# A hybrid transformer layer on eight cores: GpSimd takes a quarter of each normalised tile, and the scale of the next tile is prepared early

## What was changed

GpSimd makes the bias, and normalises columns 3072 to 4095 of each tile; ScalarE normalises columns 0 to 3071 in two instructions of 2048 and 1024. ScalarE makes the scale of tile n+1 between its two evictions of tile n. VectorE keeps the statistics, its evictions, and the negated mean of the eight own tiles, which now stands in an order of its own. The load of a tile's second half waits for GpSimd too (`s_pq`), and so does the last group of transposes. Of the 32 mask blocks two are loaded; GpSimd makes the other 30 from the second of them, two after each of tiles 15 to 29. GpSimd issues its DMAs between tiles.

```diff
@@ -532,6 +534,7 @@
             sp.dma_start(xt[:, n % 3, 0:2048], src[:, 0:2048]).then_inc(d_x[n % 3], 16)
             if n >= 3:
                 sp.wait_ge(s_ap, 2 * (n - 2))
+                sp.wait_ge(s_pq, n - 2)
             sp.dma_start(xt[:, n % 3, 2048:4096], src[:, 2048:4096]).then_inc(d_x2[n % 3], 16)
         def load_slice(k):
             st, cb, w4 = k // 32, (k // 4) % 8, k % 4
@@ -635,17 +638,46 @@
             g.dma_start(wq_bf[slot_of(k)][:].rearrange("p c n -> p (c n)"), wq[k]
                         ).then_inc(d_wq[slot_of(k)], 16)
 
-        g.wait_ge(s_st, 4)
-        for k in range(6):
-            load_quarter(k)
-        g.wait_ge(s_st, 14)
-        g.dma_start(mask[:], dmask[:]).then_inc(d_mask, 16)
-        g.wait_ge(s_st, 17)
-        g.dma_start(wrpp_bf[:].rearrange("p c n -> p (c n)"), wrppt[:]).then_inc(d_wrpp, 16)
-        g.dma_start(bias_bf_d[:], biasb[:]).then_inc(d_pcs, 16)
-        for k in range(6, 8):
-            g.wait_ge(s_fq, k - 5)
-            load_quarter(k)
+        def tile_bias(n):
+            g.wait_ge(s_r, n + 1)
+            g.tensor_scalar(mbcol[:, n % 2:n % 2 + 1], bnst[:, n % 2, 0:1],
+                            rcol[:, n % 2:n % 2 + 1], -1.0, ALU.mult, ALU.mult
+                            ).then_inc(s_mb, 1)
+
+        def apply_quarter(n):
+            g.wait_ge(s_mb, n + 1)
+            if n >= 2:
+                g.wait_ge(s_tr, 4 * (n - 1))
+            g.tensor_scalar(ln_bf[:, n % 2, 3072:4096], xt[:, n % 3, 3072:4096],
+                            rcol[:, n % 2:n % 2 + 1], mbcol[:, n % 2:n % 2 + 1],
+                            ALU.mult, ALU.add).then_inc(s_pq, 1)
+
+        for n in range(NX):
+            tile_bias(n)
+            apply_quarter(n)
+            if n == 2:
+                for k in range(6):
+                    load_quarter(k)
+            if n == 12:
+                g.dma_start(mask[:, 0:256], dmask[:]).then_inc(d_mask, 16)
+            if n == 13:
+                g.dma_start(wrpp_bf[:].rearrange("p c n -> p (c n)"), wrppt[:]
+                            ).then_inc(d_wrpp, 16)
+                g.dma_start(bias_bf_d[:], biasb[:]).then_inc(d_pcs, 16)
+            if n == 16 or n == 19:
+                k = 6 + (n - 16) // 3
+                g.wait_ge(s_fq, k - 5)
+                load_quarter(k)
+            if n == 29:
+                pass
+            if n >= 15 and n < 30:
+                if n == 15:
+                    g.wait_ge(d_mask, 16)
+                for b in range(2 * n - 28, 2 * n - 26):
+                    ins = g.tensor_scalar(mask[:, 128 * b:128 * (b + 1)], mask[:, 128:256],
+                                          1.0, -128.0 * (b - 1), ALU.mult, ALU.add)
+                if n == 29:
+                    ins.then_inc(s_mk, 1)
 
         g.wait_ge(s_kv, NX)
         for k in range(8, 8 + RING):
@@ -750,6 +782,8 @@
                 if fg % 2 == 0:
 
                     pe.wait_ge(s_ap, 2 * n + fg // 2 + 1)
+                if fg == 3:
+                    pe.wait_ge(s_pq, n + 1)
                 if n >= 1:
                     if fg % 2 == 0:
                         pe.wait_ge(s_ea, 2 * (n - 1) + fg // 2 + 1)
@@ -1088,6 +1122,8 @@
 
         def tile_scale(n):
             act.wait_ge(s_st, n + 1)
+            if n >= 2:
+                act.wait_ge(s_pq, n - 1)
             act.activation(rcol[:, n % 2:n % 2 + 1], bnst[:, n % 2, 1:2], AF.Ln,
                            bias=eps1[:]).then_inc(s_ln, 1)
             act.wait_ge(s_ln, n + 1)
@@ -1099,8 +1135,8 @@
             if n >= 2:
                 act.wait_ge(s_tr, 4 * (n - 1))
             for k in range(2):
-                act.activation(ln_bf[:, n % 2, 2048 * k:2048 * (k + 1)],
-                               xt[:, n % 3, 2048 * k:2048 * (k + 1)], AF.Identity,
+                c0, c1 = 2048 * k, 2048 + 1024 * k
+                act.activation(ln_bf[:, n % 2, c0:c1], xt[:, n % 3, c0:c1], AF.Identity,
                                bias=mbcol[:, n % 2:n % 2 + 1],
                                scale=rcol[:, n % 2:n % 2 + 1]).then_inc(s_ap, 1)
 
@@ -1108,6 +1144,8 @@
             if n >= NT + 2:
                 act.wait_ge(s_kv, n - 1)
             for fg in (0, 2):
+                if fg == 2 and n + 1 < NX:
+                    tile_scale(n + 1)
                 act.wait_ge(s_tr, 4 * n + fg + 1)
                 dst = lnT_own[:, 8 * fg:8 * fg + 8, 128 * n:128 * (n + 1)] if n < NT else \
                     lnTk[:, n % 2, 8 * fg:8 * fg + 8, :]
@@ -1129,9 +1167,9 @@
                                AF.Identity,
                                scale=1.0 / (SLOPES[h] * math.sqrt(HD))).then_inc(s_qe, 1)
 
+        tile_scale(0)
         for n in range(NX + 1):
             if n < NX:
-                tile_scale(n)
                 tile_apply(n)
             if 1 <= n <= NX:
                 evict_keys_values(n - 1)
@@ -1384,16 +1422,14 @@
                 ins = v.bn_stats(bn6[:, n % 2, g8, :], xt[:, n % 3, 512 * g8:512 * (g8 + 1)])
             ins.then_inc(s_bn, 1)
             v.wait_ge(s_bn, n + 1)
+            if n >= 2:
+                v.wait_ge(s_mb, n - 1)
             v.bn_aggr(bnst[:, n % 2, :], bn6[:, n % 2, :, :]).then_inc(s_st, 1)
 
-        def tile_bias(n):
-            v.wait_ge(s_r, n + 1)
-            v.tensor_scalar(mbcol[:, n % 2:n % 2 + 1], bnst[:, n % 2, 0:1],
-                            rcol[:, n % 2:n % 2 + 1], -1.0, ALU.mult, ALU.mult
-                            ).then_inc(s_mb, 1)
-            if n < NT:
-                v.tensor_scalar(nm0[:, n:n + 1], bnst[:, n % 2, 0:1], -1.0, 0.0,
-                                ALU.mult, ALU.add).then_inc(s_nm, 1)
+        def own_mean(n):
+            v.wait_ge(s_st, n + 1)
+            v.tensor_scalar(nm0[:, n:n + 1], bnst[:, n % 2, 0:1], -1.0, 0.0,
+                            ALU.mult, ALU.add).then_inc(s_nm, 1)
 
         def evict_odd(n):
             if n >= NT + 2:
@@ -1409,10 +1445,11 @@
                 tile_stats(n)
             if n >= 1:
                 evict_odd(n - 1)
-            if n < NX:
-                tile_bias(n)
+            if n < NT:
+                own_mean(n)
 
         v.wait_ge(d_mask, 16)
+        v.wait_ge(s_mk, 1)
 
         def evict_pairs(n):
             h = JOBS[n][0]
@@ -1832,8 +1869,8 @@
         valid = np.ones((128, 32), dtype=np.float32)
         valid[:, :3 - j] = 0.0
 
-        dm = np.empty((128, MB, 128), dtype=np.float32)
-        for bl in range(MB):
+        dm = np.empty((128, 2, 128), dtype=np.float32)
+        for bl in range(2):
             dist = prow - pcol - 128 * bl
             dm[:, bl, :] = np.where(dist <= 0, dist, -60000.0)
         in_maps.append({
```

More of the change, by code:

```diff
@@ L260, in build_program @@
     wbr = nc.dram_tensor("wbr", [128, 8192], F32, kind="ExternalInput").ap()
-    dmask = nc.dram_tensor("dmask", [128, MB * 128], F32, kind="ExternalInput").ap()
+    dmask = nc.dram_tensor("dmask", [128, 256], F32, kind="ExternalInput").ap()
     y = nc.dram_tensor("y", [T, D], F32, kind="ExternalOutput").ap()
@@ L416, in build_program @@
     d_mask = sem("d_mask")
+    s_mk = sem("s_mk")
+    s_pq = sem("s_pq")
     d_wrpp = sem("d_wrpp")
@@ L1843 @@
             "wrppt": wrppt, "basespp": basespp, "gate": gate, "wbr": wbr, "valid": valid,
-            "dmask": dm.reshape(128, MB * 128),
+            "dmask": dm.reshape(128, 256),
         })
```

## The computation

```python
x = x + attn(_layernorm(x), Wqkv, Wo)        # _layernorm(x) = (x - m) / sqrt(v + eps), over 4096 columns
qkv = hidden_states @ Wqkv                    # 32 query heads of 128, one key head, one value head
scores = einsum('bqhd,bkd->bhqk', q, k) * scale
scores = where(pos_k <= pos_q, scores + slopes[h] * (pos_k - pos_q), NEG_INF)
probs = softmax(scores); attn = einsum('bhqk,bkd->bqhd', probs, v)
```

## Where the time went without the edit

| what | value |
|---|---|
| median of 3 runs | 2333.66 us |
| profiled execution, its own time | 2330.92 us |
| span of the slowest core (core 4) | 2329.3 us |
| spans of the 8 cores | 2307.6 to 2329.3 us |
| TensorE busy | 2142.5 us (92%) |
| VectorE busy | 1559.5 us (67%) |
| ScalarE busy | 1154.1 us (50%) |
| GpSimd busy | 139.0 us (6%) |
| HBM read and written | 491.19 MB and 144.71 MB |

### One profiled run, no edit

One profiled execution on the slowest core, in us unless ns is written; L12 is line 12 of the kernel. 1 busy time (PEld: TensorE's weight loads), 2 busy tenths in 40 slices (PEclk: granted clock), 3 DMA queues, 4 the chain that ended last, 5 costly groups with the idle time before them and its releaser, 6 DMA issues.

```text
span 2329.3 us, 48891 instructions; the slowest of 8 cores (2307.6 to 2329.3 us)
## 1 busy us (share of the span) xinstructions
PE 2142.5 (92%) x17991; PEld 1307.3 (56%) x18272; DVE 1559.5 (67%) x3057; ACT 1154.1 (50%) x1568; POOL 139.0 (6%) x241
## 2 busy tenths in 40 slices
PE   4789899999999999999899999999899999999775
PEld 3778655666777677777554444445444444444332
DVE  5888544567777677777410028898588856887287
ACT  4889633455666566666432232356424652343340
POOL 0000111111111111100000000000000000000100
PEclk8999999999999999999999999999999999999887
DMA  9999698899999999999867777698867968678566
GB/s 262 311 298 302 133 131 117 120 124 119 119 123 119 120 118 120 121 112 111 202 191 217 219 224 248 186 303 268 266 212 232 299 221 272 217 235 263 202 245 266
DMA packets 177831, 463.75 MB, mean 199 GB/s; under 512 B 11616, under 2 KB 11776, under 8 KB 165376
## 3 DMA queue, kind: packets, MB, share of 16 engines
q0 software_dynamic: 58336, 164.85, 44.6%
q1 hardware_dynamic: 119264, 295.77, 40.6%
HBM read 491.19 MB, written 144.71 MB: 273 GB/s over the span
## 4 chain that ended last, share of the span: by engine, by line
PE 69%; DVE 14%; DMA 7%; issue 5%; ACT 4%; SPq 0%; DVEq 0%; ACTq 0%; POOLq 0%
PE psm L897 31%; PE psq L795 17%; PE pss L820 7%; PE pv L836 7%; DVE bn L1384 4%; DVE probs L1435 2%; DMA xt<-xk 2%; PE psy L1015 2%; PE psD L999 1%; DMA wsl<-wo_bf_d 1%; PE psF L921 1%; DMA wkv_bf<-wkv 1%; DMA wsl<-wbt_bf_d 1%; ACT q_bf L1128 1%; DVE Tb L1586 1%
## 5 line engine op out<-in xcount | busy, mean ns | idle before, releaser
L897 PE MATMUL psm<-wsl,actT 128*128 128x512 bf16 x3984 | 913.8, 381 | 16.0 <-DMA wsl<-wo_bf_d 5.0
L1435 DVE TENSOR_TENSOR probs<-pss,mask 128x1024 f32<-128x1024 f32 (+6 forms) x585 | 534.2, 939 | 188.1 <-PE pss L820 163.8
L897 PEld LDWEIGHTS psm<-wsl,actT 128*128 128x128 bf16 x4096 | 389.9, 98 | 458.9 <-issue 28.7
L1150 ACT ACTIVATE probsT<-probs 128x1024 bf16<-128x1024 f32 (+1 forms) x436 | 454.7, 1047 | 366.9 <-DVE probs L1435 358.9
L795 PE MATMUL psq<-lnT_own,wq_bf 128*128 128x512 bf16 x1883 | 474.1, 381 | 13.4 <-DMA wq_bf<-wq 3.1
L836 PEld LDWEIGHTS pv<-vt,probsT 128*128 128x128 bf16 x3446 | 228.8, 98 | 110.3 <-issue 25.8
L836 PE MATMUL pv<-vt,probsT 128*128 128x129 bf16 x3446 | 269.8, 221 | 19.2 <-ACT probsT L1150 8.2
L1448 DVE TENSOR_TENSOR xs<-psm,xs 128x512 f32<-128x512 f32 x128 | 87.5, 687 | 296.8 <-PE psm L897 196.5
L1166 ACT ACTIVATE xb<-xs,nm 128x512 bf16<-128x512 f32 x128 | 92.1, 720 | 377.5 <-DVE xs L1448 377.3
L820 PE MATMUL pss<-q_bf,kfm 128*128 128x128 bf16 x3446 | 264.8, 219 | 13.1 <-ACT q_bf L1128 7.8
L795 PEld LDWEIGHTS psq<-lnT_own,wq_bf 128*128 128x128 bf16 x2048 | 184.8, 98 | 158.0 <-issue 8.8
(11 more groups left out here) (167 smaller groups left out, 1654.6 us busy)
## 6 DMA issues: line engine op xcount, KB each, us to landing
wsl<-wo_bf_d SPq DMA_DIRECT2D x64, 1024.0 KB, 7.8
wsl<-wbt_bf_d SPq DMA_DIRECT2D x64, 1024.0 KB, 8.8
xt<-xk SPq DMA_DIRECT2D x48, 1024.0 KB, 8.1
wq_bf<-wq POOLq DMA_DIRECT2D x128, 256.0 KB, 9.0
wo_bf_d<-wo POOLq DMA_DIRECT2D x32, 1024.0 KB, 12.3
wbt_bf_d<-wbt POOLq DMA_DIRECT2D x32, 1024.0 KB, 15.7
x_d<-xs SPq DMA_DIRECT2D x128, 256.0 KB, 9.3
xbuf<-x_d POOLq DMA_DIRECT2D x12, 2048.0 KB, 13.1
```

Source lines behind the costliest of these rows:

```text
L897: ins = pe.matmul(psm[t][:], actT[st % 2][:, f, 128 * t:128 * (t + 1)], wsl[k % 4][:, ff, :], start=(f == 0), stop=(f == NF - 1 and st < 2))
L1150: act.activation(probsT[:, n % 3, 0:w], probs[:, n % 2, 0:w], AF.Exp, scale=SLOPES[h]).then_inc(s_ex, 1)
L1435: ins = v.tensor_tensor(probs[:, n % 2, 128 * pos:128 * (pos + cnt)], pss[n % 2][:, 128 * pos:128 * (pos + cnt)], mask[:, 128 * b:128 * (b ...
```

## Timing with the edit

The kernel now needs 1.0% less time.

| | before | with the change |
|---|---|---|
| median | 2338.69 us (5 runs) | 2312.75 us (5 runs) |
| ratio, 95% interval | | 0.9900 [0.9885, 0.9915] |
| profiled execution, its own time | 2330.92 us | 2312.75 us |
| span of the slowest core | 2329.3 us | 2311.2 us |
| first exponential of the attention stage starts, mean of 8 cores | 274.4 us | 258.0 us |

The kernel is 1.0% faster, about 23 us (20 to 27 by the interval). The medians hold one disturbed run each, which the ratio leaves out. The last three rows are worked out from the traces; 16.4 us of the gain stand at the end of the first stage.

A forecast was written before the change was run, and what follows sets the result against it. The prediction took VectorE's serial first-stage loop as the bound, then VectorE and TensorE, capped by transfers. Loop 8.6 us plus mask about 3 less late transfers about 2 gave 9.6 us less: 2324 us, range 2316 to 2335.

The forecast's parts named there:

- The chain of each tile runs through VectorE's statistics, the aggregate, ScalarE's last eviction, the scale and the bias to the next statistics.: First stage: this serial path sets the 7.18 us a tile; the change takes eviction, scale and bias out of it.
- The loop shortens from 7.18 to 6.75 us, and 20 tiles gain 8.6 us.: First stage: VectorE's remaining work, with TensorE close, limits each tile; about 20 of 32 tiles gain 0.43 us each.
- Two mask blocks in place of 32 free 3 us, and late transfers in the faster loop take 2 back.: First-stage loads: the smaller mask transfer frees about 3 us; transfers late in the faster loop cost about 2 us.
- the cap: First-stage transfers: 2.1 MB a tile at 323 GB/s takes 6.5 us, which limits the faster loop.
- ScalarE loses 1.04 us a tile by the quarter.: First-stage normalisation: ScalarE sheds a quarter of 2 x 2.088 us, leaving about 6.2 us a tile, no limit.
- GpSimd's arithmetic may slow VectorE's statistics by a tenth.: First-stage rival: 0.5 us a tile lost, or late transposes; no loop gain, 2334 us or slightly more; no separate chance given.
- The later stages are unchanged.: After the first stage: nothing gained there; these stages only start earlier by the first stage's 9.6 us.

## Looking back

### Why the prediction had the direction, but the size too small and the loop through the wrong engine

**The main cause.** The first stage, which takes 32 tiles through statistics, normalisation, transposes and the key and value products, went from 7.18 us a tile to 6.57 (medians of the last 22 steps on the 8 cores). What had held it was ScalarE's serial loop: normalise, evict, make the scale of the next tile, wait for its bias. Its work is 6.60 us a tile: with ScalarE normalising whole tiles but the scale made early, its normalisations follow each other every 6.60 us without idle time. The loop took 7.18, and 0.47 of the difference went while the scale it had just made went to VectorE and came back as the bias. The timeline of the kernel before shows that turn, with 0.47 us of idle time in its last line:

```profile
194.91 0.20 ACT L1094 ACTIVATE rcol<-rcol 128x1 f32<-128x1 f32 x1
195.22 0.21 DVE L1391 TENSOR_SCALAR mbcol<-bnst,rcol 128x1 f32<-128x1 f32 x1 [1.58 <-ACT rcol L1094]
195.35 4.84 DVE L1384 BATCH_NORM_STATS2 bn<-xt 128x6 f32<-128x512 f32 x8
195.58 4.08 ACT L1102 ACTIVATE ln_bf<-xt,mbcol,rcol 128x2048 bf16<-128x2048 f32 x2 [0.47 <-DVE mbcol L1391]
```

With the bias on GpSimd, but the late scale and the whole tile on ScalarE, the wait was 0.58 us and the loop 7.29. The early scale hides this turn behind an eviction; GpSimd's quarter takes 0.85 us of work out of the loop. Either brings the loop down to about the next limits: without the quarter to ScalarE's own 6.60 us, with it to TensorE's 6.5. Without the quarter the attention stage starts at 261.5 us, with the late scale at 260.4, with both parts in at 258.0, and with neither at 273.1, where the kernel before had 274.4. They are not to be added.

**"The chain of each tile runs through VectorE's statistics, the aggregate, ScalarE's last eviction, the scale and the bias to the next statistics."** This step failed: the parts are there, but this path was not the one that held the tile. In the very tile that the prediction read:

```profile
184.53 1.93 ACT L1114 COPY lnTk<-psT 128x1024 bf16<-128x1024 bf16 x2
184.95 0.37 DVE L1387 BATCH_NORM_AGGREGATE bnst<-bn 128x2 f32<-128x48 f32 x1
...
186.34 0.32 ACT L1091 ACTIVATE rcol<-bnst,eps 128x1 f32<-128x1 f32 x1
```

The aggregate is done at 185.32 us and the scale begins at 186.34, a full microsecond later and with no idle time of ScalarE before it. In the kernel's text the eviction waits for a transpose, not for the aggregate. So ScalarE's own order set the pace, and the bias on GpSimd, which frees VectorE of that wait, left the loop at 7.29 us. That the direction came out right is in part luck: the two parts that shorten ScalarE's loop, the early scale and the quarter, were in the same change. The prediction counted the quarter as relief for an engine that was no limit; ScalarE was the limit before, and is none now. With the bias back on VectorE and all else kept the ratio is 0.9904, as good as with the change; with the bias moved alone, beside the small mask, it is 0.9998.

**"The loop shortens from 7.18 to 6.75 us, and 20 tiles gain 8.6 us."** The limit was a little off. The prediction took VectorE's statistics, aggregate and evictions and TensorE's work at about 6.7 each; measured was TensorE at 3 x 1.79 us for keys, values and transposes and 1.15 for the query matmuls as a mean, 6.5 together, with VectorE just under it. With the full mask still loaded, the loop part brought 8.2 us over the 22 steps (162.6 to 154.4). That this is close to 8.6 is luck: the undisturbed tiles gained more than 0.43 us each (the median step is 6.65), and late loads took a part back. VectorE waited 3.9 us for loads in these 22 tiles before (a mean of the cores), and 7.7 with the faster loop and the full mask.

**"Two mask blocks in place of 32 free 3 us, and late transfers in the faster loop take 2 back."** Here the sum failed. Over the 22 steps the small mask alone brought 3.6 us (162.6 to 159.0), near the 3 forecast. The loop part alone brought 8.2. Both together brought 15.5 (162.6 to 147.1): 3.7 us more than the two added, where the prediction took 2 off. In the faster loop the mask's transfer is worth 7.3 us (154.4 to 147.1). A tile is 2.1 MB; at 7.18 us it needs 292 GB/s, and the transfers ran at 321 to 329 GB/s in the stretches where they were busy throughout, so a late load can be made up in part. At 6.5 us it needs 322 GB/s, all there is, and 2 MB of mask cost their full time, by an estimate from that rate 6.1 us. What makes up the rest was not measured by itself. With the full mask in the fast loop one load took 20.00 us, every engine ran short of work, and TensorE's granted clock was 0.93 in that stretch, where it was 1.00 with the small mask. The prediction saw the cap and wrote it down as a loss from the loop, not as a price on every other megabyte. With the small mask VectorE waited only 1.4 us for loads in those tiles.

**"ScalarE loses 1.04 us a tile by the quarter."** It lost 0.85: two instructions of 2.088 us became one of the same size and one of 1.23, more than half of 2.088.

**"GpSimd's arithmetic may slow VectorE's statistics by a tenth."** It did not: 678 ns an instruction in place of 680. On the slowest core of the changed kernel, from 150 to 235 us, the statistics that overlapped GpSimd's normalisation for over half of their time took 678 ns, those that did not overlap it 677. The Trainium skill, page "SBUF — State Buffer", section "Who interferes with whom", says that a VectorE instruction with at most one SBUF input and outside the two-port modes does not contend with GpSimd; the statistics read one tensor, and the trace agrees.

**"The later stages are unchanged."** In their instructions, yes, but the prediction put them at nothing and about 4.5 us of the gain against its starting time of 2333.66 us (the median of the first 3 runs) lie outside the first stage. With 16.4 us for the first stage in place of 9.6 the forecast would have been 2317 us, inside its range from 2316; measured was 2312.75. The attention stage took 853.3 us before and 849.5 after, as a mean of the cores, and between 848.6 and 854.8 in the six variants, none of which touches it. TensorE lost 3.6 us there to the half clock before and 2.3 after. That goes with the length in the other traces too: the longest, 854.8 us, lost 4.3, and the shortest, 848.6, lost 2.3, in a kernel without either loop part. So most of these 3.8 us may be scatter between executions, and that they belong to the change is not shown. The rest up to 23 us lies inside the interval of the ratio. None of the runs settles where it comes from.

### What to carry to other kernels

When an engine makes a small value, hands it to another and waits for it to come back, count that turn as part of its loop: here 0.47 us of a loop of 7.18. A chain of waits that passes from engine to engine can hide which one sets the pace: look at which engine is never idle except for that turn. Two edits that both shorten one loop, only down to the next limit, are not added. And when a loop becomes as fast as its transfers, every other transfer in that stage must be priced again, at its full time: the same 2 MB were worth 3.6 us in the slow loop and 7.3 in the fast one.

### What the runs showed of the hardware

GpSimd normalised 128x1024 from f32 into bf16 in 1.20 us, with the scale and the bias as columns. The Trainium skill, page "GPSIMD Engine Reference", section "4.1 Engine selection", calls one-input elementwise work on GpSimd roughly line-rate; the trace fits that, as ScalarE needed 1.23 us for the same shape in the same kernel:

```profile
L1139 ACT ACTIVATE ln_bf<-xt,mbcol,rcol 128x1024 bf16<-128x1024 f32 x8 | 9.8, 1228 | 0.0
```

The bias of one column took 0.26 us on GpSimd and 0.21 on VectorE; the turn through GpSimd kept ScalarE idle for 0.58 us, that through VectorE for 0.47.
